# Cross-attention scores from 64-row TensorE tiles, accumulated over key tiles in PSUM

## The edit

The keys and queries are laid out twice, in rows 0 to 63 and 64 to 127. The two halves of the queries now lie one in each set of rows (`qhi`, `qlo`), and each score matmul works on 64 rows, for one half, into that half's bank. What is multiplied is no longer a key tile but its difference from the tile before it (`dhi`, `dlo`), and the product is added to what stands in PSUM, so that the bank holds the scores of one tile after another. The maximum is subtracted once a unit, at its first tile, by a pair of matmuls with `pick` and `mneg`. The maxima are found from the high parts alone, by pairs of 64-row matmuls. One exponential instruction takes both banks. GpSimd forms the doubled rotated keys and their differences; there are twice as many key transposes.

```diff
-        mxp = sb("mxp", [P, QT, 2])
+        dkv = sb("dkv", [P, KT, 2, DC])
+        kvn = sb("kvn", [P, 2, KT, 2, DC])
+        mxp = sb("mxp", [P, 4, 2, QT // 2])
         mx = sb("mx", [P, QT])
         mrow = sb("mrow", [QT, 2, 2, P], f32r)
-        arr = sb("arr", [P, 11264], f32r)
-        Q1 = arr[:, 0:2048].rearrange("p (s n) -> p s n", s=2)
-        Q2 = arr[:, 2048:4096].rearrange("p (s n) -> p s n", s=2)
-        kcat = arr[:, 4096:7424].rearrange("p (s n) -> p s n", s=2)
-        khs = arr[:, 7424:10752].rearrange("p (s n) -> p s n", s=2)
+        arr = sb("arr", [P, 12672], f32r)
+        qhi = arr[:, 0:1024].rearrange("p (s n) -> p s n", s=2)
+        qlo = arr[:, 1024:2048].rearrange("p (s n) -> p s n", s=2)
+        mneg = arr[:, 2048:2560]
+        pick = arr[:, 2560:2688]
+        khi = arr[:, 2688:6016].rearrange("p (s n) -> p s n", s=2)
+        dhi = arr[:, 6016:9344].rearrange("p (s n) -> p s n", s=2)
+        dlo = arr[:, 9344:12672].rearrange("p (s n) -> p s n", s=2)
...
-        SLOTS = {0: (), 1: (1,), 2: (1, 2)}
-        KPREP_AT = {(1, 5): 0, (1, 8): 1, (2, 5): 2, (2, 8): 3}
+        KPREP_AT = {(1, 5): 0, (1, 7): 1, (1, 9): 2, (2, 5): 3, (2, 7): 4, (2, 9): 5, (3, 5): 6, (3, 7): 7}
...
-                if n >= 2:
-                    sp.wait_ge(s_sc, 2 * KT * (n - 1))
+                if n:
+                    sp.wait_ge(s_sc, KT * (n - 1) + 1)
                 for half in range(2):
-                    sp.dma_start(Q2[64 + half:65 + half, n % 2, :].rearrange("o (t q) -> o t q", t=QT).bitcast(f32),
-                                 mrow[:, n % 2, half, :].bitcast(f32)).then_inc(s_mq, 16)
+                    for part in range(2):
+                        row = 64 * half + part
+                        sp.dma_start(mneg[row:row + 1, :].rearrange("o (t q) -> o t q", t=QT // 2).bitcast(f32),
+                                     mrow[4 * half:4 * half + 4, n % 2, part, :].bitcast(f32)).then_inc(s_mq, 16)
 
...
-            def key_transposes(out_bank, b, i):
+            def key_transposes(out_bank, keys, i):
                 for n, kt in enumerate(kgroup(i)):
-                    last = nc.tensor.transpose(ps[0:DC, out_bank, n * P:(n + 1) * P], kvn[:, b % 2, kt, :], ident[:, :])
+                    twice = keys[:, kt, :, :].rearrange("p h d -> p (h d)")
+                    last = nc.tensor.transpose(ps[:, out_bank, n * P:(n + 1) * P], twice, ident[:, :])
                 return last
 
-            def scores(g, kt, between):
+            def scores(g, kt):
                 n, b, m = KT * g + kt, g // UNITS, P if kt < KT - 1 else LAST
                 if kt == 0:
-                    pe.wait_ge(s_qlo, 2 * g + 2)
-                for half in range(2):
-                    cols = slice(half * 512, half * 512 + 512)
-                    if n:
-                        pe.wait_ge(s_exp, 2 * n - 1 + half)
-                    else:
-                        evacuated(pe, user[half])
-                    mm(ps[0:m, half, :], kcat[:, b % 2, kt * P:kt * P + m], Q1[:, g % 2, cols], start=True, stop=False)
-                    if kt == 0 and half == 0:
-                        pe.wait_ge(s_mq, 32 * (g + 1))
-                    mm(ps[0:m, half, :], khs[:, b % 2, kt * P:kt * P + m], Q2[:, g % 2, cols],
-                       start=False, stop=True).then_inc(s_sc, 1)
-                    between(half)
-
-            def context(n, between=lambda slot: None):
+                    pe.wait_ge(s_qlo, g + 1)
+                if n:
+                    pe.wait_ge(s_exp, n)
+                else:
+                    evacuated(pe, user[0])
+                    evacuated(pe, user[1])
+                    evacuated(pe, ("KD", 3))
+                if kt == 0 and g % UNITS == 0 and g:
+                    pe.wait_ge(s_klo, 4 * b)
+                at = slice(kt * P, kt * P + m)
+                for w, q in ((dhi, qhi), (dlo, qhi), (dhi, qlo)):
+                    for half in range(2):
+                        rows = slice(64 * half, 64 * half + 64)
+                        last = mm(ps[0:m, half, :], w[rows, b % 2, at], q[rows, g % 2, :],
+                                  start=kt == 0 and w is dhi and q is qhi, stop=kt > 0 and q is qlo, skip_group_check=True)
+                if kt == 0:
+                    if g == 0:
+                        pe.wait_ge(s_const, 2)
+                    pe.wait_ge(s_mq, 64 * (g + 1))
+                    for half in range(2):
+                        rows = slice(64 * half, 64 * half + 64)
+                        last = mm(ps[:, half, :], pick[rows, :], mneg[rows, :], start=False, stop=True, skip_group_check=True)
+                last.then_inc(s_sc, 1)
...
+                pe.wait_ge(s_exp, n + 1)
                 for r in range(2):
-                    pe.wait_ge(s_exp, 2 * n + r + 1)
-                    last = mm(ps[64 * r:64 * r + 64, 2, :], kvn[0:m, (g // UNITS) % 2, kt, :],
+                    last = mm(ps[64 * r:64 * r + 64, 2, :], kvn[0:m, (g // UNITS) % 2, kt, 0, :],
                               probs[0:m, n % 4, r * 512:r * 512 + 512], start=kt == 0, stop=kt == KT - 1)
                 last.then_inc(s_pv, 1)
...
             def max_chunk(g, i):
-                c = NCHUNK * g + i
+                c, b = NCHUNK * g + i, g // UNITS
                 if i == 0:
-                    pe.wait_ge(s_qlo, 2 * g + 1)
+                    pe.wait_ge(s_qhi, g + 1)
+                    if g == 0:
+                        evacuated(pe, ("K", 3))
+                    elif g % UNITS == 0:
+                        pe.wait_ge(s_khi, 4 + 8 * (b - 1) + 4)
                 if i == 1:
-                    pe.wait_ge(s_qlo, 2 * g + 2)
+                    pe.wait_ge(s_qlo, g + 1)
                 if i >= 2 or g:
                     pe.wait_ge(s_mrd, c - 1)
-                t, half = divmod(i, 2)
-                for q in range(2):
-                    at = (2 * half + q) * CW
-                    last = mm(ps[:, 4 + 2 * (c % 2) + q, 0:CW], Q1[:, g % 2, t * P:(t + 1) * P],
-                              kcat[:, (g // UNITS) % 2, at:at + CW], start=True, stop=True)
+                t, part = divmod(i, 4)
+                at = slice(part * CW, part * CW + CW)
+                for half in range(2):
+                    rows = slice(64 * half, 64 * half + 64)
+                    last = mm(ps[:, 4 + 2 * (c % 2) + half, 0:CW], qhi[rows, g % 2, t * P:(t + 1) * P],
+                              khi[rows, b % 2, at], start=True, stop=True)
                 last.then_inc(s_mch, 1)
...
+                    scores(g, kt)
+                    if g + 1 < G:
+                        for i in chunks_beside(kt):
+                            max_chunk(g + 1, i)
                     if kt == KT - 1 and g + 2 < G:
                         project_queries(g + 2)
                     if KT * g + kt > 0:
-                        context(KT * g + kt - 1, between)
+                        context(KT * g + kt - 1)
...
-                for half in range(2):
-                    act.wait_ge(s_sc, 2 * n + half + 1)
-                    acts(probs[0:m, n % 4, half * 512:half * 512 + 512], ps[0:m, half, :], ACT.Exp).then_inc(s_exp, 1)
+                act.wait_ge(s_sc, n + 1)
+                acts(probs[0:m, n % 4, :].rearrange("p (h q) -> p h q", h=2), ps[0:m, 0:2, :], ACT.Exp).then_inc(s_exp, 1)
...
-                    act.wait_ge(s_sc, 2 * KT * (g - 1))
-                for r in range(2):
-                    last = acts(Q1[0:64, g % 2, 512 * r:512 * r + 512], ps[64 * r:64 * r + 64, 6, :], ACT.Copy)
-                last.then_inc(s_qhi, 1)
+                    act.wait_ge(s_sc, KT * (g - 1))
+                acts(qhi[:, g % 2, :], ps[:, 6, :], ACT.Copy).then_inc(s_qhi, 1)
...
+                if b == 1:
+                    evacuated(pool, ("KD", 3))
+                elif b:
                     pool.wait_ge(s_klo, 4 * (b - 1))
                 hd = DC // 2
-                nc.gpsimd.tensor_tensor(kvn[:, b % 2, :, :], kraw[:, :, :], kcos[:, 0], ALU.mult)
-                nc.gpsimd.tensor_tensor(kt2[:, :, 0:hd], kraw[:, :, hd:DC], kcos[:, 1, :, 0:hd], ALU.mult)
-                ins = nc.gpsimd.tensor_tensor(kt2[:, :, hd:DC], kraw[:, :, 0:hd], kcos[:, 1, :, hd:DC], ALU.mult)
+                nc.gpsimd.tensor_tensor(dkv[:, :, 1, :], kraw[:, :, :], kcos[:, 0], ALU.mult)
+                nc.gpsimd.tensor_tensor(dkv[:, :, 0, 0:hd], kraw[:, :, hd:DC], kcos[:, 1, :, 0:hd], ALU.mult)
+                ins = nc.gpsimd.tensor_tensor(dkv[:, :, 0, hd:DC], kraw[:, :, 0:hd], kcos[:, 1, :, hd:DC], ALU.mult)
                 ins.then_inc(s_kraw, 1)
                 pool.wait_ge(s_kraw, b + 1)
-                nc.gpsimd.tensor_tensor(kvn[:, b % 2, :, :], kvn[:, b % 2, :, :], kt2[:, :, :], ALU.add).then_inc(s_rope, 1)
+                nc.gpsimd.tensor_tensor(kvn[:, b % 2, :, :, :], dkv[:, :, 0:1, :].broadcast_to([P, KT, 2, DC]),
```

(141 more changed lines are left out.)

## The program it belongs to

```python
kv_rope = kv_c * cos[None] + _rotate_half(kv_c) * sin[None]
q_r = jnp.einsum('bshq,hqr->bhsr', q_big, W_qr)
k_r = jnp.einsum('bld,hdr->bhlr', kv_rope, W_kr)
scores = jnp.einsum('bhsr,bhlr->bhsl', q_r, k_r)
attn = jax.nn.softmax(scores, axis=-1)
ctx_c = jnp.einsum('bhsl,bld->bhsd', attn, kv_rope)
ctx_lat = jnp.einsum('bhsd,hkd->bshk', ctx_c, w_kc_kv)
out = ctx_lat.reshape(b, s, H * K) @ Wo.T
```

## The kernel as it stood

| | before |
|---|---|
| time, median of 3 runs | 967.73 us (967.14 to 969.34) |
| the profiled execution's span | 966.2 us |
| busy in the span | PE 947.3, DVE 624.8, ACT 414.6, POOL 328.5 us |
| of 150 to 650 us | PE 499.67, PEld 258.63, DVE 396.59, ACT 239.66, POOL 226.69 us, PEclk 1.00 |
| of 650 to 690 us | PE 39.24, DVE 17.00, ACT 19.57, POOL 20.01 us |
| of 690 to 966 us (feed-forward) | PE 269.71, DVE 122.47, ACT 94.18, POOL 47.11 us |
| chain that ended last | PE 90%, POOL 4%, DVE 2% |

### One profiled run, no edit

The page is one execution under the profiler, slowest core; times in us unless marked ns, Lnnn a source line. Parts: engine busy times, 40 slices in busy tenths (PEclk is TensorE's granted clock), DMA queues, the critical chain, the costliest instruction groups (busy, mean ns, idle before and its releaser), DMA issues.

```text
span 966.2 us, 12060 instructions
## 1 busy us (share of the span) xinstructions
PE 947.3 (98%) x4284; PEld 581.8 (60%) x4284; DVE 624.8 (65%) x816; ACT 414.6 (43%) x750; POOL 328.5 (34%) x160
## 2 busy tenths in 40 slices
PE   6999999999999999999999999999999999999997
PEld 3777555555555555555554555553687777777776
DVE  3457678778778788777787787783356444444444
ACT  3245344544445454445545445445225333333332
POOL 3200055344356353347344443445311121212120
PEclk9999999999999999999999999999999999999999
DMA  9120000000000000000000000000111111111111
GB/s 305 69 88 1 19 1 1 1 1 0 19 1 1 1 0 1 19 1 1 0 1 1 2 0 1 1 1 1 39 39 36 42 45 50 53 42 57 38 38 44
DMA packets 8878, 25.65 MB, mean 27 GB/s; under 512 B 1441, under 2 KB 1953, under 8 KB 8737
## 3 DMA queue, kind: packets, MB, share of 16 engines
q1 hardware_dynamic: 8832, 25.06, 8.0%
HBM read 23.87 MB, written 1.05 MB: 26 GB/s over the span
## 4 chain that ended last, share of the span: by engine, by line
PE 90%; POOL 4%; DVE 2%; issue 1%; ACT 1%; DMA 1%; DVEq 0%; SPq 0%; POOLq 0%; ACTq 0%
PE ps L390 20%; PE ps L622 13%; PE ps L374 11%; PE ps L422 11%; PE ps L377 9%; PE ps L646 8%; PE ps L590 3%; PE ps L407 2%; PE ps L634 2%; PE ps L435 2%; PE ps L513 1%; POOL big L981 1%; PE ps L467 1%; POOL kvn L963 1%; PE ps L522 1%
## 5 line engine op out<-in xcount | busy, mean ns | idle before, releaser
L752 ACT ACTIVATE big<-ps 128x512 f32<-128x512 f32 (+1 forms) x416 | 225.5, 594 | 264.2 <-PE ps L377 261.7
L1075 DVE TENSOR_REDUCE mxp<-ps 128x1 f32<-128x804 f32 x256 | 249.9, 990 | 69.3 <-PE ps L422 68.1
L390 PE MATMUL ps<-big,kvn 128*64 128x512 f32 (+1 forms) x832 | 224.2, 618 | 0.0
L981 POOL TENSOR_TENSOR big<-big 128x1024 f32<-128x1024 f32 x64 | 152.4, 2381 | 170.2 <-ACT big L752 170.2
L374 PE MATMUL ps<-arr 128*128 128x512 f32 (+1 forms) x416 | 177.6, 427 | 1.2 <-DVE arr L1057 1.0
L377 PE MATMUL ps<-arr 128*128 128x512 f32 (+1 forms) x416 | 164.1, 394 | 0.8 <-DMA arr<-mrow 0.8
L622 PE MATMUL ps<-arr 128*128 128x512 f32 x600 | 146.2, 392 | 0.3 <-issue 0.2
L422 PE MATMUL ps<-arr 128*128 128x402 f32 x512 | 146.2, 367 | 0.0
L422 PEld LDWEIGHTS ps<-arr 128*128 128x128 f32 x512 | 88.4, 188 | 88.2 <-issue 55.5
L374 PEld LDWEIGHTS ps<-arr 128*128 128x128 f32 (+1 forms) x416 | 76.5, 184 | 100.7 <-ACT big L752 64.9
L622 PEld LDWEIGHTS ps<-arr 128*128 128x128 f32 x600 | 109.5, 188 | 21.6 <-issue 0.4
(11 more groups left out here) (137 smaller groups left out, 794.6 us busy)
## 6 DMA issues: line engine op xcount, KB each, us to landing
big<-in_ffw SPq DMA_DIRECT2D x25, 448.0 KB, 3.2
big<-in_wq SPq DMA_DIRECT2D x4, 512.0 KB, 14.1
big<-in_wo SPq DMA_DIRECT2D x4, 512.0 KB, 5.6
kraw<-in_ctxk SPq DMA_DIRECT2D x4, 416.0 KB, 3.4
big<-in_wkcq SPq DMA_DIRECT2D x4, 384.0 KB, 13.3
x_sb<-in_x SPq DMA_DIRECT2D x2, 512.0 KB, 6.5
out<-x_sb SPq DMA_DIRECT2D x4, 256.0 KB, 2.1
kcos<-in_rope SPq DMA_DIRECT2D x1, 832.0 KB, 18.1
```

Of the source, the lines that this page charges most:

```text
L390: last = mm(ps[64 * r:64 * r + 64, 2, :], kvn[0:m, (g // UNITS) % 2, kt, :], probs[0:m, n % 4, r * 512:r * 512 + 512], start=kt == 0, stop ...
L752: acts(probs[0:m, n % 4, half * 512:half * 512 + 512], ps[0:m, half, :], ACT.Exp).then_inc(s_exp, 1)
L981: nc.gpsimd.tensor_tensor(accP, accP, probs[:, n % 4, :], ALU.add).then_inc(s_addP, 1)
L1075: V.reduce_max(mxp[:, t, half:half + 1], ps[:, 4 + 2 * half:6 + 2 * half, 0:CW], AX.XY).then_inc(s_mrd, 1)
```

## Timing with the edit

Run time went up by 0.6%.

The changed kernel takes 973.63 us (median of 4 runs, 973.28 to 976.58) beside 968.11 us for the kernel before: a ratio of 1.006, 95% interval 1.0041 to 1.0078. It is slower by 5.5 us, and the profiled executions show the same: spans of 971.4 and 966.2 us.

A forecast was written before the change was run, and what follows sets the result against it. TensorE was taken to bound the kernel from about 100 to 690 us. From 967.7 us, 66 saved in the units, plus 21 for rotation stalls and 2 for additional transposes and maximum matmuls, gave 925 us, range 890 to 975.

The forecast's parts named there:

- additional transposes and matmuls: Additional transposes and maximum matmuls in the changed kernel: a cost of about 2 us.
- 64-row tiles overlap as 64-column tiles do: TensorE's score and maximum matmuls: two 64-row tiles overlap, saving 0.51 us a key tile, 6.6 us of a unit's 36.4.
- The strongest rival: TensorE's 64-row tiles run one after another: six score matmuls take 1.4 us, about 1060 us in all; slower had 0.16.
- the exponential would hold a tile at 2.05 us or more: Next scores wait for the whole exponential: 0.7 us scores, about 1.1 exponential, about 0.25 hand-overs, at least 2.05 a tile.
- A unit of 32 us: Each attention unit takes 32 us, beside some 26 us of VectorE work: 4.4 us times 15 units, 66 us saved.
- The stall of the rotation: GpSimd's rotation of the next keys grows by about 6 us, so three batches stall about 7 us each, 21 in all.

The follow-up runs named there:

- the pieces: Changed kernel with GpSimd's rotation of the next keys cut into four pieces between its additions, in place of one block: 954.64 us, 0.9852 of the kernel before.

## Afterwards

### Why the prediction was wrong

The forecast was 925 us, the sum of 66 us saved in the units, 21 us lost to three stalls of the key rotation and 2 us for additional transposes and matmuls. The kernel became slower instead, 973.6 us beside 968.1. **The main cause: the units saved 28 us and not 66, because VectorE's reductions of the maxima, hidden behind TensorE before, now hold it up; and the key rotation on GpSimd costs 28 us, as much as the units gain.** With half of each reduction left out the changed kernel took 953.8 us, with the rotation done for two of the 13 key tiles only 945.7 us, and with both 924.8 us.

By the traces, the 15 units that find the next unit's maximum gain 28 us where the rotation's block is taken away (3 us in the first, 25 in the next 14); the block takes 28 us back; the attention starts 5 us later. That is the 5 us by which the kernel is slower. Of the 48 us between forecast and result, 38 lie in the units, 7 in the rotation and 3 at the start.

- **That 64-row tiles overlap as 64-column tiles do** was right. Six score matmuls of 64 rows take 0.80 us where four of 128 rows took 0.92, so a pair costs 0.27 us where 0.23 was reckoned. A chunk's two matmuls take 0.28 us instead of 0.46, and two chunks in one tile 0.46. The Trainium skill says that matmuls at different tile positions run concurrently in the array ("TensorE: Matmul & The Clock Gate", Part 3: Packing small matmuls — row/col tiling). The trace agrees: one after another, six at 0.23 us would have taken 1.4 us. The strongest rival, that they do so, for 1060 us, did not come about. TensorE's own work fell by about 5 us a unit where 6.6 was reckoned (an estimate from these distances: 13 score groups, four single chunks and six pairs of chunks).
- **That the exponential would hold a tile at 2.05 us or more** was right: from one tile's scores over the exponential to the next scores are 2.16 us where a tile has one chunk. A tile with two chunks takes 2.27 us, which is TensorE's own work (0.80, 0.46 and 1.01 us). This was not what failed.
- **A unit of 32 us was the step that failed.** A plain unit, without the stall and without key transposes, takes 34.4 us (36.5 before), and all 15 gained 28 us and not 66. The forecast put VectorE's 26 us of work beside a unit of 32 us and took it to fit. A busy share says nothing of order: 16 reductions of 0.99 us, six additions and a correction of the reciprocal run in one queue, some of them behind waits for ScalarE, and only two pairs of PSUM banks lie between TensorE and the reductions. In the plain unit of the trace TensorE waited for reductions for 0.75, 0.40 and 0.91 us, 2.06 of the 2.4 us by which it exceeds 32. With half of each reduction left out the changed kernel took 953.8 us, 20 us less; with the same edit in the kernel before, nothing changed (968.1 beside 968.4 us). So these reductions were hidden before the change and are exposed by it. The Trainium skill has this in general ("TensorEngine Tiling (Array Packing)", PSUM Bottleneck): tiling speeds up TensorE and not the evacuation of PSUM. The trace agrees, with 990 ns a chunk on either side of the change. The rest of what was missing in the units lies partly in the order of VectorE's queue (with the halved reductions TensorE still waited 0.33 and 0.61 us in a plain unit), and perhaps in the units with key transposes (up to 1.5 us longer than a plain one with the rotation short and the reductions halved); it was not separated further.
- **The stall of the rotation** was right in its place and its length, and too small in its price: three stalls of 7 us were forecast, TensorE stood idle for 7.45 to 7.48 us each time, and the block costs 28 us. What was left out is that TensorE came back at the lower of its two clocks: the granted clock was 0.50 (1.2 GHz) from 305.2 to 315.0 us, so the matmuls behind the stall took almost twice their time, in all about 2.9 us more. The run with the short rotation left out nearly the whole block, also the part that was there before the change, when TensorE did not wait for it; a block of the old length beside the faster tiles was not run.
- **The start of the attention** had no term beyond the 2 us for additional transposes and matmuls, which were not measured by themselves. The first exponential came 4.9 us later, and mostly for another reason: GpSimd's longer first rotation ran beside two scalings of probabilities on VectorE, which took 4.15 and 3.67 us. With the sum and the difference held back until these were done, the scalings took 1.31 and 0.62 us, the first exponential came 4.25 us earlier, and the kernel took 970.2 us.

With the rotation short and the reductions halved the kernel took 924.8 us. That it meets the forecast's 925 is chance: the forecast held 21 us of stalls that are not in this kernel, and the whole work of the reductions, half of which is not.

### What to carry to other kernels

When one engine is made faster, count for every queue that it feeds not how much work there is but what stands ahead of each piece, and how many buffers lie between; taking half of a neighbour's work away, before and after the change, shows whether it is hidden. Preparing a new layout (doubled and differenced keys) is work too: look at what waits for the engine that does it, and at which instructions of other engines it runs beside. Cutting a long block into pieces pays less where a piece runs beside an instruction of a neighbouring engine that others wait for: here the pieces gave 19 us of the 28 that the block cost.

### What the runs showed of the hardware

- In these runs a long GpSimd instruction held up VectorE instructions that take all their data from SBUF until it had ended or nearly so: an addition of two tiles took 3.64 us beside a GpSimd sum of 3.73 (1.2 us otherwise), and two pairs of scalings 4.15 and 3.67 us beside GpSimd instructions of 3.69 and 3.44 (0.62 us otherwise). VectorE's reductions of a chunk, which read PSUM, took 0.98 to 1.00 us with GpSimd at work or not. The Trainium skill states it ("SBUF — State Buffer", Who interferes with whom): the two engines share a port pair, an exclusive lock under which the one that comes second blocks. The runs agree: the addition began 1.18 us after the sum and ended 1.09 us behind it.
- A pair of 64-row fp32r matmuls of 512 columns in different banks takes 0.27 us where one of 128 rows takes 0.23 us, so the pairing was worth a factor of about 1.7 and not 2.
- TensorE stood idle for 7.45 us from 301.4 us on. The granted clock was 0.50 from 305.2 us, still within that idle time, to 315.0 us, so also for the first 6 us of matmuls behind it. With the rotation short it was 1.00 from 150 to 650 us.
